# A vision tower on one core: new opening order with useless products, experts combined in halves

**Profile.** How to read it: one execution, slowest core, us unless ns; L and a number is a source line. 1 busy time by engine, 2 the same in 40 slices (tenths; PEclk the granted TensorE clock), 3 DMA queues, 4 the chain that set the end, 5 groups by cost and what they waited for, 6 DMA issues and landing times.

```text
span 558.5 us, 12004 instructions
## 1 busy us (share of the span) xinstructions
PE 506.9 (91%) x3850; PEld 424.5 (76%) x3850; DVE 375.7 (67%) x943; ACT 272.9 (49%) x634; POOL 190.3 (34%) x257
## 2 busy tenths in 40 slices
PE   2969999999999887789999999999999989889996
PEld 2758878878787665567778888888888778668885
DVE  4554464555466667565997878878878787648874
ACT  3021213232331363547668777777777886434332
POOL 3320321322323311375463364364363311222230
PEclk9788899999999999999999999999999999979999
DMA  8741333243140500000000000000000000000000
GB/s 318 285 175 38 141 150 120 80 175 150 31 169 0 179 2 2 0 1 2 1 1 2 2 0 0 0 0 0 0 0 0 2 0 1 2 9 21 21 18 22
DMA packets 8685, 29.60 MB, mean 53 GB/s; under 512 B 1936, under 2 KB 3152, under 8 KB 6352
## 3 DMA queue, kind: packets, MB, share of 16 engines
q1 hardware_dynamic: 8656, 29.23, 14.4%
HBM read 27.98 MB, written 1.25 MB: 52 GB/s over the span
## 4 chain that ended last, share of the span: by engine, by line
PE 42%; DVE 5%; issue 5%; ACT 3%; POOL 1%; DVEq 1%; POOLq 0%; ACTq 0%
PE score L2051 6%; PE tb L1803 3%; PE score L1868 3%; PE bz L2081 3%; PE tb L1805 3%; PE tb L1804 3%; PE bank L1805 3%; PE bank L1804 3%; PE bank L1803 3%; PE tb L1886 2%; PE bz L2063 2%; PE bz L1817 2%; PE bz L1803 1%; DVE we_h L1433 1%; PE tb L1817 1%
## 5 line engine op out<-in xcount | busy, mean ns | idle before, releaser
L378 POOL TENSOR_TENSOR h<-h,scaled 114x256 f32 (+1 forms) x88 | 69.0, 784 | 49.3 <-ACT scaled L681 42.7
L330 POOL TENSOR_TENSOR small<-small,half 114x1 f32<-114x1 f32 x44 | 25.7, 584 | 139.4 <-DVE small L964 139.3
L547 ACT ACTIVATE p_exp<-sc,cst 114x608 f32<-114x608 f32 x66 | 48.1, 794 | 24.7 <-DVE sc L1045 24.7
L1915 PE MATMUL bz<-ebuf 128*128 128x256 f32 x256 | 58.9, 383 | 0.0
L1915 PEld LDWEIGHTS bz<-ebuf 128*128 128x128 f32 x256 | 47.8, 192 | 6.0 <-issue 0.2
L1886 PE MATMUL tb<-cst,p_exp 114*114 114x114 f32 x352 | 44.0, 266 | 9.0 <-ACT p_exp L547 3.4
L555 ACT ACTIVATE pt<-tb 114x456 f32<-114x456 f32 x66 | 34.6, 556 | 35.3 <-PE tb L1886 35.3
L2051 PE MATMUL score<-v,pt 114*114 114x137 f32 x352 | 48.9, 282 | 0.3 <-ACT o L648 0.3
L1886 PEld LDWEIGHTS tb<-cst,p_exp 114*114 114x114 f32 x352 | 35.2, 134 | 18.2 <-ACT pt L555 6.7
L681 ACT ACTIVATE scaled<-bank,gl 114x256 f32<-114x256 f32 x88 | 39.0, 473 | 17.3 <-DVE gl L1249 5.9
L2051 PEld LDWEIGHTS score<-v,pt 114*114 114x114 f32 x352 | 44.1, 178 | 2.1 <-issue 0.4
(11 more groups left out here) (216 smaller groups left out, 1338.7 us busy)
## 6 DMA issues: line engine op xcount, KB each, us to landing
ebuf<-in_w_in SPq DMA_DIRECT2D x8, 1024.0 KB, 4.8
ebuf<-in_w_out SPq DMA_DIRECT2D x8, 1024.0 KB, 6.8
x_raw<-in_x_tiles SPq DMA_DIRECT2D x11, 342.0 KB, 3.0
out<-h SPq DMA_DIRECT2D x10, 114.0 KB
raw<-in_w_a SPq DMA_DIRECT2D x4, 256.0 KB, 4.2
ebuf<-in_fc SPq DMA_DIRECT2D x1, 1024.0 KB, 5.6
ebuf<-in_proj SPq DMA_DIRECT2D x1, 1024.0 KB, 7.6
raw<-in_w_a SPq DMA_DIRECT2D x2, 384.0 KB, 5.2
```

The costliest lines, as they stand in the source:

```text
L378: gp.tensor_tensor(h[0:R, t, :], h[0:R, t, :], scaled[0:R, e % 4, :], ALU.add).then_inc(moe_acc, 1)
L547: act.activation(p_exp[0:R, :, b * S:(b + 1) * S], sc[0:R], ACT.Exp, bias=cst[0:R, CB + b:CB + b + 1], scale=SCALE).then_inc(exps, 1)
L1915: last = pe.matmul(bz[:, m * D:(m + 1) * D], ebuf[:, 0, c * D + m * P:c * D + (m + 1) * P], ebuf[:, 1, c * D:(c + 1) * D], start=(c == 0), ...
```

**Timings so far.**

- median of three runs: 561.04 us
- the profiled execution: 560.32 us, span 558.5 us
- TensorE busy: 506.9 us (91%)
- VectorE, ScalarE, GpSimd busy: 375.7, 272.9, 190.3 us
- 0 to 57.9 us: TensorE busy, granted clock: 42.48 us, 0.88
- 57.9 to 200 us: TensorE busy, granted clock: 132.64 us, 0.99
- the loop's first matmul on TensorE: at 57.88 us

**Reference program.**

```python
x   = concat(cls, concat(cls_token, patches @ W.T + b) + pos)        # embedding
xn  = norm(x); q, k, v = rope(xn Wq), rope(xn Wk), xn Wv              # 16 heads of 16, causal softmax
x   = x + softmax(mask(q k.T / 4)) v @ Wo.T
# mixture of 8 experts, two per row, no function between the two products:
h = xt @ w_in[e].T ; y += gates[:, e:e+1] * (h @ w_out[e].T)          # w_in 1024x256, w_out 256x1024
# then a second attention (normed, with 8 value ranks mixed), a residual MLP, and a ternary MLP at the end
```

**Patch.** TensorE gets twelve products of a constant tile before the first patch product and fourteen after it; nothing reads them. Expert products go chunk by chunk over both halves of rows, and each half of the chunks has its own arrival semaphore and its own two DMAs, started when that half of the buffer is free. Tile 1's normalization, transposes and q/k/v come before tile 0's transposed probabilities. The preparation moves behind expert 1 and uses another PSUM bank. GpSimd splits its first piece of the second layer's weights later. The order of two late loads is swapped.

```diff
-            def load_expert(e):
-                sp.dma_start(ebuf[:, 0, :], w_in[e]).then_inc(expert_in, 16)
-                sp.dma_start(ebuf[:, 1, :], w_out[e]).then_inc(expert_in, 16)
+            def load_expert(e, half_):
+                part = slice(half_ * HC * D // 2, (half_ + 1) * HC * D // 2)
+                sp.dma_start(ebuf[:, 0, part], w_in[e][:, part]).then_inc(expert_in[half_], 16)
+                sp.dma_start(ebuf[:, 1, part], w_out[e][:, part]).then_inc(expert_in[half_], 16)
...
             with sp.Fori(1, E) as t:
                 load_x(t + 1)
+                sp.wait_ge(half_combined, t)
+                load_expert(t, 0)
                 sp.wait_ge(combined, t)
-                load_expert(t)
+                load_expert(t, 1)
             load_x(E + 1)
-            load_x(E + 2)
             sp.wait_ge(combined, E)
             sp.dma_start(ebuf[:, 0, :], fc).then_inc(fc_in, 16)
             sp.dma_start(ebuf[:, 1, :], proj).then_inc(proj_in, 16)
+            load_x(E + 2)
...
             a1_rope(0)
-            gp.wait_ge(wc_in, 64)
-            split_wc(1)
             rstd(nA, 1)
             split_x(2)
             a1_rope(1)
+            gp.wait_ge(wc_in, 64)
+            split_wc(1)
...
             a1_q(0)
             softmax_exp(0)
+            a1_x(1)
             expert_hi(0)
             a1_pt(0, (0, 2))
-            a1_x(1)
+            a1_v(1)
             a2_o(0)
-            a1_v(1)
...
             softmax_sub(0)
-            expert_lo(0)
-            prep_products()
             a1_moments(1)
-            a1_pt(0, (1, 3))
             a1_normed(1)
             a1_x(1)
+            a1_rope(1)
+            a1_pt(0, (1, 3))
+            expert_lo(0)
             a2_recip(0)
             a2_o(0)
-            a1_rope(1)
             a2_lo(0)
             a1_k(1, (0, 1))
+            prep_products()
+            a1_moments(2)
+            a2_res(0)
             expert_lo(1)
-            a1_moments(2)
             prep_out()
-            a2_res(0)
             a1_normed(2)
...
-            def combine(e, m, chunks=range(HC)):
-
-                if m == 0 and 0 in chunks:
-                    pe.wait_ge(expert_in, 32 * e + 32)
+            def combine(e, chunks):
+
+                if 0 in chunks:
+                    pe.wait_ge(expert_in[0], 32 * e + 32)
                     since(pe, we_lo, e)
+                if HC // 2 in chunks:
+                    pe.wait_ge(expert_in[1], 32 * e + 32)
                 for c in chunks:
-                    last = pe.matmul(bz[:, m * D:(m + 1) * D], ebuf[:, 0, c * D + m * P:c * D + (m + 1) * P],
-                                     ebuf[:, 1, c * D:(c + 1) * D], start=(c == 0), stop=(c == HC - 1))
-                if m == DC - 1 and HC - 1 in chunks:
+                    for m in range(DC):
+                        last = pe.matmul(bz[:, m * D:(m + 1) * D], ebuf[:, 0, c * D + m * P:c * D + (m + 1) * P],
+                                         ebuf[:, 1, c * D:(c + 1) * D], start=(c == 0 and m == 0),
+                                         stop=(c == HC - 1 and m == DC - 1))
+                if HC // 2 - 1 in chunks:
+                    last.then_inc(half_combined, 1)
+                if HC - 1 in chunks:
                     last.then_inc(combined, 1)
 
+            def warm(n):
+                for i in range(n):
+                    pe.matmul(bz[:, 0:P], ones[:], ones[:], start=True, stop=True)
+
+            pe.wait_ge(init, 2)
+            warm(12)
             pe.wait_ge(init, 7)
             a1_patch(0)
+            warm(14)
             pe.wait_ge(cst_in, 16)
             a1_x(0)
             pe.wait_ge(wa_lo, 5)
             a1_qk(0)
             a1_v(0)
-            combine(0, 0, (0, 1, 2, 3))
+            combine(0, (0, 1))
             a1_qT(0)
             a1_kT(0)
-            combine(0, 0, (4, 5, 6, 7))
+            combine(0, (2, 3))
             pe.wait_ge(table, 3)
             scores(0, True)
-            combine(0, 1)
             a1_patch(1)
+            combine(0, (4, 5, 6, 7))
...
             def a_step(t):
                 scores(t - 1, True)
                 a1_x(t)
-                combine(t, 0)
+                combine(t, (0, 1, 2, 3))
                 a1_qk(t)
                 a1_v(t)
                 a1_turn(t - 1)
-                combine(t, 1)
+                combine(t, (4, 5, 6, 7))
...
-            a1_turn(0)
             a1_x(1)
-            a2_pv(0)
             a1_qk(1)
             a1_v(1)
-            combine(1, 0)
+            a1_turn(0)
+            a2_pv(0)
             a1_qT(1)
             a1_kT(1)
-            combine(1, 1)
             a1_patch(2)
-            prep_qv()
+            combine(1, (0, 1, 2, 3))
             pe.wait_ge(wa_lo, 6)
             a2_wo(0)
+            combine(1, (4, 5, 6, 7))
+            prep_qv()
```

More of the change, by code:

```diff
@@ L218, in vit_tower @@
         wqkv_in = sems("wqkv0_in wqkv1_in")
-        cst_in, vec_in, row_in, rest_in, wo_in, wc_in, wqv_in, x_in, expert_in, fc_in, proj_in, lnw_in, stored = sems(
-            "cst_in vec_in row_in rest_in wo_in wc_in wqv_in x_in expert_in fc_in proj_in lnw_in stored")
+        cst_in, vec_in, row_in, rest_in, wo_in, wc_in, wqv_in, x_in, fc_in, proj_in, lnw_in, stored = sems(
+            "cst_in vec_in row_in rest_in wo_in wc_in wqv_in x_in fc_in proj_in lnw_in stored")
         init, table, wa_hi, wa_lo, wc_split, x_split, prep, prep_mm = sems(
@@ L227, in vit_tower @@
         pv0_mm, rinv0_ready, o_ready, wo_mm, res0 = sems("pv0_mm rinv0_ready o_ready wo_mm res0")
-        combined, we_hi, we_lo = sems("combined we_hi we_lo")
+        half_combined, combined, we_hi, we_lo = sems("half_combined combined we_hi we_lo")
+        expert_in = sems("expert0_in expert1_in")
         gate_mm, gate_step, gate_exp, moe_mm, moe_scaled, moe_acc = sems(
@@ L280, in _ @@
             load_x(1)
-            load_expert(0)
+            load_expert(0, 0)
+            load_expert(0, 1)
             sp.dma_start(row[:, BV:RW], rows[:, BV:RW]).then_inc(rest_in, 16)
@@ L1124, in prep_out @@
                 dve.wait_ge(prep_mm, 1)
-                V.tensor_copy(wv[:, :, VW + RK:W2], bz[:, 0:2 * H].rearrange("p (c h) -> p c h", c=DC)).then_inc(prep, 1)
-                V.tensor_scalar(cb[:], bz[:, 2 * H:3 * H], row[:, BS:BS + 1], None, ALU.add).then_inc(prep, 1)
+                V.tensor_copy(wv[:, :, VW + RK:W2], bk[2][:, D:D + 2 * H].rearrange("p (c h) -> p c h", c=DC)).then_inc(prep, 1)
+                V.tensor_scalar(cb[:], bk[2][:, D + 2 * H:D + 3 * H], row[:, BS:BS + 1], None, ALU.add).then_inc(prep, 1)
             def a_step(t):
@@ L1938, in prep_qv @@
                 pe.wait_ge(table, 11)
-                pe.wait_ge(we_lo, 2)
+                pe.wait_ge(v0_ready, 2)
                 for c in range(4):
                     for m in range(DC):
-                        pe.matmul(bz[:, m * H + 4 * c:m * H + 4 * c + 4], wq[:, c * D + m * P:c * D + (m + 1) * P],
+                        pe.matmul(bk[2][:, D + m * H + 4 * c:D + m * H + 4 * c + 4], wq[:, c * D + m * P:c * D + (m + 1) * P],
                                   pre[:, 3 * VW:3 * VW + 4], start=True, stop=True)
-                pe.matmul(bz[:, 2 * H:3 * H], ones[:], pre[:, 3 * VW + 4:3 * VW + 20], start=True, stop=True).then_inc(prep_mm, 1)
+                pe.matmul(bk[2][:, D + 2 * H:D + 3 * H], ones[:], pre[:, 3 * VW + 4:3 * VW + 20], start=True, stop=True).then_inc(prep_mm, 1)
             def a1_turn(t, groups=range(4)):
```

**Effect.** The edit saved 1.6% of the run time.

The changed kernel took 552.14 us, the median of four executions of 550.58, 550.69, 553.59 and 2678 us; its ratio to the kernel before is 0.9841, 95% interval 0.9801 to 0.9881. Ratios and intervals are of fast executions alone, without those over 1.5% above the fastest of their kernel: here that is the one of 2678 us, and further down four of the ten with the useless products alone. In a second, later series the changed kernel took 553.0 us, with a ratio of 0.9915 (0.9875 to 0.9956). Over both, its ten executions without the long one have a median of 552.6 us; 51 executions of the kernel before had 560.4 us, from 556.25 to 562.59, so a single one says little. The kernel before itself had medians of 560.4 us (31 executions) and 557.85 us (16) in the two series of the experiments, so kernels of different series are compared by their ratios.

What follows compares the result with a forecast made beforehand. TensorE, busy for 91% of the span, was taken as the bound. Gains of 1.5 + 1.9 + 2 + 1.5, about 7 us, less 1 us for the preparation products, led to 555.0 us, range 551.8 to 558.6.

Steps and rivals of the forecast that it cites:

- The opening: The 58 us ahead of the loop: faster clock and less idle time, about 7 us earlier into the loop.
- The 1 us: Just ahead of the loop: preparation products with small tiles and a wait for their copies, 1 us taken off.
- The useless products at the start: Around tile 0's patch: they fill idle time without delaying real work, winning 1.5 us there and 1.9 us behind.
- The term for 15 to 20 us: Behind the wait for the first normalized rows: granted clock 0.50 loses about 2.0 us, of which 1.9 us is won.
- The middle: Between tile 0's scores and the loop: net 1.5 us of idle time, and 1.5 to 2.4 us of clock at 40 to 50 us.
- The step that failed: Experts' fetches: halves free no wait that the loop shows, counted as nothing.
- The feared case: At the start: float32 useless products delay first patch and transpose by 4 to 5 us; time about 562 us.

**Why the prediction was right, with one step wrong and two terms mis-sized.**

**Cause.** The change made the kernel some 5 to 9 us faster (ratios 0.9841 and 0.9915 in two series; medians of 560.4 us over 51 executions before and 552.6 us over ten after), mainly because TensorE runs more of its opening at full clock instead of half; the removed idle time is the smaller part. By the traces of before and after the loop is entered 6.55 us earlier (57.88 and 51.33 us), and time without real work accounts for 0.9 us of that (15.5 and 14.6 us). The loop's first pass is 1.6 us shorter too (20.8 and 19.2 us), again by the clock, but not in every execution: in a second trace of the changed kernel the loop was entered at 50.20 us, and its first pass took 20.8 us as before.

**Size.** 555.0 us was forecast, range 551.8 to 558.6, which is 0.989 of the time before; 552.14 us and a ratio of 0.9841 were measured, and 553.0 us and 0.9915 in a second series. The direction and the range held, and the forecast ratio lies between the two measured ones. The opening was to win 7 us, less 1 us for the preparation products that stay just ahead of the loop; 6.55 us was measured, and 7.7 us in the second trace. The 1 us was about right: TensorE waited 0.8 us there for the preparation's copy. But the sum came out so well partly by luck, as a start that was counted too high and a middle that was counted too low cancel; both follow below.

Behind the first pass the two profiled executions differ by another 1.5 us of their 9.7 us. A fall of the clock at 480 to 500 us costs the kernel before some 2.3 us: the products from the wait of 1.73 us to the end of the group behind the wait of 1.19 us take 8.4 us there, and 6.1 us after the change, where a fall at 210 to 220 us takes part of it back. In all four traces of the old order the clock falls there (8.3 to 9.0 us for these products), and in none of the four of the new order (6.1 us each), though the waits ahead of them are the same within 0.01 us in all eight. Whether the order brings this, or the moment at which each execution comes there, was not tested; so part of the gain may lie here.

**The useless products at the start** were said to sit in time that is idle anyway and to win 1.5 us at the patch and 1.9 us behind it, 3.4 us in all. That is right in kind and too high in size. In four traces with them tile 0's scores begin at 20.9 to 22.3 us, in four without at 23.3 to 25.0 us, which is 2.6 us between the means; between the first traces of before and after it is 1.9 us. The patch, from 6.3 to 10.4 us before, ran from 6.45 to 9.4 us, as it still waited 0.4 us for weights. The term for 15 to 20 us was too sure: the clock there was 0.66 in the first trace of the changed kernel, and full in the second. What they win in time is less well known than in the traces. With them alone added to the kernel before the ratio was 0.9947 (0.9905 to 0.9988), about 3 us, but without the four of its ten executions that took 562 us or more; with these the means are 559.2 and 559.9 us.

The Trainium skill's page "TensorE: Matmul & The Clock Gate", section "Part 1: The HAM clock gate", has two states, 1.2 and 2.4 GHz, says that an idle TensorE drops to the lower one, and that the number of slow matmuls at a kernel's start differs from run to run of one kernel. The traces agree: 256 columns took 0.21 us in the first patch of before and 0.12 us in the second tile's, and the one kernel showed both paces for q/k/v at 15 to 18 us in its two traces.

**The middle.** The prediction counted 1.5 us of idle time (waits of 1.9 and 2.1 us removed, 2.5 us of new ones) and 1.5 to 2.4 us of clock. The two waits went, and two new ones of 0.9 and 0.8 us came, so 2.3 us of idle time was won, of which the wait for the preparation's copy took 0.8 us back. The clock was the larger part and was counted too low. From tile 0's scores to the loop the old order took 33.6 us with and without useless products at the start (32.4 us where the experts went in halves, as the clock came back sooner), and the new order 29.0 us in four traces of four. Of these 4.6 us 1.5 is idle time, net of all waits, and 3.1 the clock. An experiment agrees: with the old order kept and the two waits merely filled with useless products the stretch took 30.8 us, 2.8 of those 4.6 us, and the kernel 556.07 us, ratio 0.9953 (0.9921 to 0.9984). All three kernels with those waits left empty show a fall behind them (granted clock 0.52 to 0.82 in 40 to 45 us); the five where they are short or filled show 1.00 there. The parts of the new order (the preparation's move, GpSimd's later split, the swapped loads) were not tried one by one.

**The step that failed.** The prediction said that fetching the experts in halves frees no wait that the loop shows, and counted nothing for it. The halves alone, in the old order, do nothing (ratio 1.001, 0.9974 to 1.0047). But without them in the new order the kernel took 559.62 us, ratio 0.9987 (0.995 to 1.0024). The loop's first pass took 25.0 us there, against 19.2 and 20.8 us in the two traces of the changed kernel, as TensorE waited 2.6 us for expert 2, whose whole fetch can be issued only when expert 1 is done, now right ahead of the loop; the half of the expert's products behind that wait took 5.41 instead of 3.62 us at a low clock. The wait was looked for in the trace of before, where the old order hid the fetch. The halves are what lets the new order keep its gain.

**The feared case** (useless products that outlast their gaps and hold back real work by 4 to 5 us) did not come: they ended at 5.99 and 12.57 us, where the real work was ready at 6.45 and 13.28 us. The first gap has little to spare: over the four traces with them the patch began at 6.33 to 6.45 us, against 6.28 to 6.41 us in the four without, and in one of them no idle time was left ahead of it.

**What to carry to other kernels.**

Where TensorE bounds, look at the pace behind its waits as well as at the waits: here a new order won 1.5 us of idle time and 3.1 us by the faster products behind it. Useless products in a gap that is empty anyway cost nothing as long as they end before the real work is ready, and they tell, as an experiment, how much of a reordering's gain is clock. When an order is moved, ask anew when each buffer comes free: a fetch that no trace shows as a wait may have been hidden by the old order alone.

**What the runs showed of the hardware.**

The granted clock in the rows does not show the slow start. In the kernel before it stands at 1.00 for 5 to 10 us, though the patch's products follow each other every 0.21 us there; in the kernel with the experts' halves alone it stands at 1.00 for 15 to 20 us too, with products of 512 columns 0.43 us apart, against 0.23 us elsewhere. TensorE's timeline of that kernel, and its row for the stretch:

```profile
16.62 0.63 PE L1809 MATMUL bank<-wa,xth 128*114 128x512 f32 x1
17.05 0.63 PE L1810 MATMUL bank<-wa,xtl 128*114 128x512 f32 x1
17.47 0.63 PE L1808 MATMUL bank<-wa,xth 128*114 128x512 f32 x1
```

```profile
15.00:20.00 5.00, 3.95 (x13) 3.27 (x13) 3.14 (x8) 0.36 (x1) 1.62 (x1) 1.00 0.73 255
```

At a kernel's start the distance of two starts is the safer reading. Also unexpected was how far the times of one kernel spread with its clock: 556.25 to 562.59 us in 51 executions of the kernel before, 1.1%, more than most of the parts measured here. Of the 47 of them whose clock is on record the 22 slowest (560.97 us and more) had a mean granted clock of 0.975 or 0.976, and the 25 others (560.4 us and less) 0.986 to 0.993.
